# The row mask as part of the row maximum on VectorE, own step lists for the first and last batches and groups, and three tiles rotated by VectorE

## The diff under test

The mask becomes an f32 tile in SBUF. VectorE adds it while it takes the row maximum, in one instruction that also writes the masked, negated scores to SBUF; ScalarE takes the exponential from there, and the PSUM buffer is free as soon as the maximum is there. The mask matmuls are gone, and rows of over 512 keys are made in two equal pieces instead of 512 and a rest. The first and the last period of each phase have lists of their own that span several batches or groups, and all lists are ordered anew; in the feed-forward phase a group's later cycles stand up to one period earlier. VectorE makes the whole rotation of tiles 0, 2 and 3.

```diff
 scores, TensorE:
-                        at_least(pe, probs_ready, s - 1)
+                        at_least(pe, max_ready, s - 1)
...
-                        for at in range(0, keys, G * P):
-                            cols = slice(at, min(at + G * P, keys))
-                            mm = split_product(ps[:, cols], (q_hi[g][h][:, tile], q_lo[g][h][:, tile]),
-                                               (k_hi[n][:, cols], k_lo[n][:, cols]),
-                                               last=cols.stop < keys)
-
-                        mm = nc.tensor.matmul(ps[:, keys - P:keys], ident_b[:], mask_b[:],
-                                              start=False, stop=True)
+                        parts = -(-keys // (G * P))
+                        width = keys // parts
+                        for part in range(parts):
+                            at = part * G * P
+                            cols = slice(part * width, (part + 1) * width)
+                            mm = split_product(ps[:, at:at + width],
+                                               (q_hi[g][h][:, tile], q_lo[g][h][:, tile]),
+                                               (k_hi[n][:, cols], k_lo[n][:, cols]))
 scores, VectorE:
-                        dve.tensor_reduce(neg_max[:, u * G + k:u * G + k + 1],
-                                          scores_ps[k % 2][:, 0:keys], AX_X, ALU.max,
-                                          negate=True).then_inc(max_ready, 1)
+                        if k == 0:
+                            before = (u - 2) % len(UNITS)
+                            at_least(dve, p_turned, (bb - (u < 2)) * BATCH_STEPS
+                                     + FIRST_STEP[before] + STEPS[before])
+                        parts = -(-keys // (G * P))
+                        ps = scores_ps[k % 2][:].rearrange("p (a c) -> p a c", c=G * P)
+                        masked = probs[u % 2][:, k, 0:keys].rearrange("p (a c) -> p a c", a=parts)
+                        dve.tensor_tensor_reduce(out=masked, in0=ps[:, 0:parts, 0:keys // parts],
+                                                 in1=mask[:, T - keys:].rearrange(
+                                                     "p (a c) -> p a c", a=parts),
+                                                 scale=-1.0, scalar=-MASKED,
+                                                 op0=ALU.add, op1=ALU.min,
+                                                 accum_out=neg_max[:, u * G + k:u * G + k + 1]
+                                                 ).then_inc(max_ready, 1)
 scores, ScalarE:
-                        nc.scalar.activation(probs[u % 2][:, k, 0:keys], scores_ps[k % 2][:, 0:keys],
-                                             ACT.Exp, bias=neg_max[:, u * G + k:u * G + k + 1],
+                        tile = probs[u % 2][:, k, 0:keys]
+                        nc.scalar.activation(tile, tile, ACT.Exp, scale=-1.0,
+                                             bias=neg_max[:, u * G + k:u * G + k + 1],
                                              accum_out=row_sum[n][:, u * G + k:u * G + k + 1]
                                              ).then_inc(probs_ready, 1)
 project, VectorE:
+                        if bb * TILES + i in ROTATED_BY_VECTOR:      # (0, 2, 3)
...
+                            q_k = ps[:, 0:3 * HS]
+                            dve.tensor_tensor(halves_of(rope_first[:]), halves_of(q_k)[:, :, ::-1, :],
+                                              sin_of(i), ALU.mult).then_inc(first_products, 1)
...
+                            dve.tensor_tensor(pieces_of(q_k), pieces_of(q_k), cos_of(i),
+                                              ALU.mult).then_inc(first_products, 1)
...
+                            dve.tensor_tensor(rot[:, t, :], q_k, rope_first[:],
+                                              ALU.add).then_inc(first_rot_ready, 1)
 lists:
+    table = {FIRST_PERIOD: FIRST_BATCHES, LAST_PERIOD: LAST_BATCHES}.get(b, BATCH_PERIODS)
...
+FIRST_PERIOD, LAST_PERIOD = 1, B - 2
...
+    table = {FILLED: FIRST_GROUPS, EMPTYING: LAST_GROUPS}.get(n, PERIODS)
...
+FILLED, EMPTYING = 1, NGROUPS - 3
 PERIODS, TensorE:
-        ("h2", -2, 1), ("h3", -1, 0), ("h2", -3, 2), ("h3", -2, 1), ("turn", 0, 0), ("turn", 0, 1),
-        ("h3", -3, 2), ("dot", -1, 0), ("global", 0, 0), ("dot", -2, 1), ("global", 0, 1),
-        ("dot", -3, 2), ("global", 0, 2), ("product", 0, 0), ("spread", -1, 1), ("spread", -2, 2),
-        ("product", 0, 1), ("product", 0, 2), ("product", 0, 3), ("h2", 0, 0),
+        ("global", 1, 1), ("global", 1, 2), ("product", 1, 0), ("spread", 0, 1), ("spread", -1, 2),
+        ("product", 1, 1), ("product", 1, 2), ("product", 1, 3), ("h2", 1, 0), ("h2", 0, 1),
+        ("h2", -1, 2), ("h3", 1, 0), ("h3", 0, 1), ("h3", -1, 2), ("turn", 2, 0), ("turn", 2, 1),
+        ("dot", 1, 0), ("dot", 0, 1), ("global", 2, 0), ("dot", -1, 2),
```

More of the change, by code:

```diff
@@ new lines @@
+        ("turn_qk", 0, 0, 2), ("project", 0, 1, 1), ("turn_p", -1, 3, 1), ("scores", 0, 0, 0),
+        ("scores", 0, 0, 1), ("turn_p", -1, 3, 2), ("turn_p", -1, 3, 3), ("attend", -1, 3, 0),
+        ("turn_p", -1, 3, 4), ("attend", -1, 3, 1), ("turn_p", -1, 3, 5), ("attend", -1, 3, 2),
+        ("project", 0, 1, 2), ("project", 0, 1, 3), ("scores", 0, 0, 2), ("scores", 0, 0, 3),
+        ("attend", -1, 3, 3), ("scores", 0, 1, 0), ("turn_p", -1, 3, 6), ("attend", -1, 3, 4),
+        ("turn_p", -1, 3, 7), ("turn_p", 0, 0, 0), ("scores", 0, 1, 1), ("attend", -1, 3, 5),
@@ new lines @@
+        ("turn_p", 0, 0, 1), ("turn_p", 0, 0, 2), ("attend", -1, 3, 6), ("attend", -1, 3, 7),
+        ("scores", 0, 1, 2), ("scores", 0, 1, 3), ("turn_p", 0, 0, 3), ("turn_qk", 0, 1, 0),
+        ("turn_qk", 0, 1, 1), ("attend", 0, 0, 0), ("turn_qk", 0, 1, 2), ("attend", 0, 0, 1),
+        ("output", -1, 1, 0), ("attend", 0, 0, 2), ("attend", 0, 0, 3), ("turn_x", 1, 0, 0),
+        ("output", -1, 1, 1), ("turn_x", 1, 0, 1), ("scores", 0, 2, 0), ("output", -1, 1, 2),
+        ("scores", 0, 2, 1), ("output", -1, 1, 3), ("project", 1, 0, 0), ("scores", 0, 2, 2),
@@ new lines @@
+        ("turn_p", 0, 1, 0), ("project", 1, 0, 1), ("turn_p", 0, 1, 1), ("scores", 0, 2, 3),
+        ("project", 1, 0, 2), ("turn_p", 0, 1, 2), ("scores", 0, 3, 0), ("turn_p", 0, 1, 3),
+        ("attend", 0, 1, 0), ("attend", 0, 1, 1), ("attend", 0, 1, 2), ("attend", 0, 1, 3),
+        ("scores", 0, 3, 1), ("turn_p", 0, 2, 0), ("turn_p", 0, 2, 1), ("project", 1, 0, 3),
+        ("scores", 0, 3, 2), ("turn_p", 0, 2, 2), ("attend", 0, 2, 0), ("turn_p", 0, 2, 3),
+        ("turn_p", 0, 2, 4), ("scores", 0, 3, 3), ("turn_x", 1, 1, 0), ("attend", 0, 2, 1),
@@ L84 @@
[L84 to L95, removed]
@@ L96 @@
-        ("turn_qk", 1, 0, 0), ("turn_qk", 1, 0, 1), ("project", 1, 1, 0), ("turn_qk", 1, 0, 2),
-        ("close", 0, 2), ("project", 1, 1, 1), ("turn_p", 0, 3, 1),
+        ("scores", -1, 1, 0), ("close", -2, 3), ("turn_p", -1, 0, 3), ("turn_qk", -1, 1, 0),
+        ("turn_qk", -1, 1, 1), ("turn_qk", -1, 1, 2), ("scores", -1, 1, 1), ("turn_x", 0, 0, 0),
+        ("turn_x", 0, 0, 1), ("scores", -1, 1, 2), ("scores", -1, 1, 3), ("close", -1, 0),
+        ("project", 0, 0, 0), ("turn_p", -1, 1, 0), ("scores", -1, 2, 0), ("scores", -1, 2, 1),
@@ new lines @@
+        ("prepare", 0), ("project", 0, 0, 1), ("turn_p", -1, 1, 1), ("scores", -1, 2, 2),
+        ("project", 0, 0, 2), ("turn_p", -1, 1, 2), ("turn_p", -1, 1, 3), ("scores", -1, 2, 3),
+        ("close", -1, 1), ("turn_p", -1, 2, 0), ("turn_p", -1, 2, 1), ("project", 0, 0, 3),
+        ("scores", -1, 3, 0), ("turn_p", -1, 2, 2), ("turn_p", -1, 2, 3), ("turn_p", -1, 2, 4),
+        ("scores", -1, 3, 1), ("turn_x", 0, 1, 0), ("scores", -1, 3, 2), ("turn_x", 0, 1, 1),
+        ("scores", -1, 3, 3), ("turn_p", -1, 2, 5), ("turn_p", -1, 2, 6), ("turn_p", -1, 2, 7),
@@ new lines @@
+        ("turn_p", -1, 3, 0), ("project", 0, 1, 0), ("turn_qk", 0, 0, 0), ("turn_qk", 0, 0, 1),
+        ("turn_qk", 0, 0, 2), ("close", -1, 2), ("project", 0, 1, 1), ("turn_p", -1, 3, 1),
+        ("turn_p", -1, 3, 2), ("turn_p", -1, 3, 3), ("scores", 0, 0, 0), ("turn_p", -1, 3, 4),
+        ("turn_p", -1, 3, 5), ("scores", 0, 0, 1), ("project", 0, 1, 2), ("project", 0, 1, 3),
+        ("scores", 0, 0, 2), ("scores", 0, 0, 3), ("turn_p", -1, 3, 6), ("turn_p", -1, 3, 7),
+        ("turn_p", 0, 0, 0), ("turn_p", 0, 0, 1), ("turn_p", 0, 0, 2),
@@ L98 @@
     ],
     "vector": [
[L100 to L117, removed]
@@ L118 @@
-        ("prepare", 1, 3), ("output", 0, 0, 3), ("prepare", 1, 4), ("prepare", 1, 5),
-        ("turn_qk", 1, 0, 0), ("turn_qk", 1, 0, 1),
+        ("scores", 0, 0, 2), ("project", 0, 1, 2), ("scores", 0, 0, 3), ("project", 0, 1, 3),
+        ("scores", 0, 1, 0), ("turn_p", -1, 3, 6), ("turn_p", -1, 3, 7), ("scores", 0, 1, 1),
+        ("turn_p", 0, 0, 0), ("turn_p", 0, 0, 1), ("turn_p", 0, 0, 2), ("scores", 0, 1, 2),
```

(147 more changed lines are left out.)

408 lines of the change are left out of this document (324 added, 84 removed), and 3 rows, old and new, of the table LAST_GROUPS.

## The computation

```python
x = x + attention(layernorm(x))
x = x + ffn(layernorm(x))

# attention, per sequence and head (head size 128)
q, k, v = rope(xn @ Wq[h].T), rope(xn @ Wk.T), xn @ Wv.T
scores = where(causal, q @ k.T * HS ** -0.5, -inf)
out = softmax(scores) @ v          # heads side by side, then @ Wo.T

# ffn
gf = global_net(mean over tokens)
for _ in range(3):
    tf = sigmoid(gelu(gelu(gelu(out @ w1 + b1) @ w2 + b2) @ w3 + b3) @ w4 + b4)
    coupling = 0.1 + adaptive_range * (0.7 * gf + 0.3 * tf - 0.5) * 2.0
    out = out + coupling * twist(out)
```

## The kernel as it stood

| | us |
|---|---|
| median of 3 runs | 821.33 (816.77 to 824.09) |
| the profiled execution's own time | 823.53 |
| its span in the profile | 821.7 |
| TensorE matmuls busy | 769.9 (94%) |
| VectorE busy | 564.9 (69%) |
| ScalarE busy | 498.3 (61%) |
| GpSimd busy | 384.7 (47%) |
| TensorE idle before L755, until GpSimd has scaled the tiles | 18.2 (2 waits, the longest 10.8) |

### Its profile

How to read it: one execution, slowest core, us unless ns; L and a number is a source line. 1 busy time by engine, 2 the same in 40 slices (tenths; PEclk the granted TensorE clock), 3 DMA queues, 4 the chain that set the end, 5 groups by cost and what they waited for, 6 DMA issues and landing times. The chain is left out here.

```text
span 821.7 us, 13556 instructions
## 1 busy us (share of the span) xinstructions
PE 769.9 (94%) x4320; PEld 601.5 (73%) x4320; DVE 564.9 (69%) x1352; ACT 498.3 (61%) x1148; POOL 384.7 (47%) x476
## 2 busy tenths in 40 slices
PE   4689999999999999999999987999999999999982
PEld 3478888888888888888888874666656666665741
DVE  3577788778777887877887863357665656766554
ACT  2366556656565566665566634457786766767663
POOL 3757526725645464375267001245554444555321
PEclk9799999999999999999999998899999989999876
DMA  7000110111011011101100008100010000000011
GB/s 208 0 2 1 52 53 1 52 52 34 19 52 53 3 51 53 39 14 52 52 2 1 1 1 263 45 1 27 27 51 27 26 26 27 26 27 26 27 51 51
DMA packets 34740, 32.38 MB, mean 39 GB/s; under 512 B 3696, under 2 KB 34416, under 8 KB 34672
## 3 DMA queue, kind: packets, MB, share of 16 engines
q1 hardware_dynamic: 34672, 31.53, 12.0%
HBM read 16.85 MB, written 14.68 MB: 38 GB/s over the span
## 5 line engine op out<-in xcount | busy, mean ns | idle before, releaser
L381 POOL TENSOR_TENSOR rope_a<-x_all,cos_sb 128x384 f32<-128x384 f32 x60 | 61.3, 1022 | 187.9 <-ACT x_all L505 185.5
L552 ACT ACTIVATE x_all<-scores_ps,neg_max 128x384 f32<-128x384 f32 (+7 forms) x128 | 94.9, 744 | 52.4 <-DVE neg_max L671 52.0
L578 DVE TENSOR_TENSOR pT_lo<-bank,pT_hi 128x512 fp32r<-128x512 f32 x192 | 103.0, 552 | 23.5 <-ACT pT_hi L505 21.7
L505 ACT ACTIVATE pT_hi<-bank 128x512 fp32r<-128x512 f32 x192 | 89.8, 491 | 42.4 <-PE bank L823 40.4
L1318 PE MATMUL cycle_ps<-h,w_sb 128*128 128x512 f32 x192 | 93.5, 625 | 6.4 <-ACT h L1096 6.4
L671 DVE TENSOR_REDUCE neg_max<-scores_ps 128x1 f32<-128x384 f32 (+7 forms) x128 | 94.6, 750 | 6.7 <-PE scores_ps L796 6.5
L823 PE MATMUL bank<-ident,x_all 128*128 128x128 f32 x576 | 85.9, 274 | 1.7 <-DVE pT_lo L578 0.7
L823 PEld LDWEIGHTS bank<-ident,x_all 128*128 128x128 f32 x576 | 67.1, 140 | 11.3 <-DVE v_lo L578 1.2
L1145 DVE TENSOR_TENSOR x0T_lo<-made_ps,x0T_hi 128x512 fp32r<-128x512 f32 x32 | 20.6, 686 | 78.5 <-ACT x0T_hi L1061 78.5
L715 PE MATMUL scores_ps<-k_hi,q_hi 128*128 128x512 f32 (+1 forms) x192 | 73.6, 383 | 0.1
L715 PE MATMUL oT_ps<-pT_hi,v_hi 128*128 128x512 f32 x192 | 72.7, 379 | 0.0
(11 more groups left out here) (130 smaller groups left out, 2028.9 us busy)
## 6 DMA issues: line engine op xcount, KB each, us to landing
x_all<-x SPq DMA_DIRECT2D x16, 512.0 KB, 3.9
out<-x_all SPq DMA_DIRECT2D x16, 512.0 KB, 2.9
x<-x_all SPq DMA_DIRECT2D x12, 512.0 KB, 2.9
x_all<-x SPq DMA_DIRECT2D x6, 1024.0 KB, 6.8
x_all<-wqkv SPq DMA_DIRECT2D x1, 512.0 KB, 5.1
sin_sb<-sin_t SPq DMA_DIRECT2D x1, 512.0 KB, 7.0
cos_sb<-cos_t SPq DMA_DIRECT2D x1, 256.0 KB, 5.7
x<-wo SPq DMA_DIRECT2D x1, 256.0 KB, 5.4
```

The source lines that it names most:

```text
L381: engine.tensor_tensor(rope_a[:].rearrange("p (c d) -> p c d", d=HALF), qk[t].rearrange("p (c d) -> p c d", d=HALF), cos, ALU.mult).then_i ...
L505: return nc.scalar.activation(out, in_, ACT.Copy)
L552: nc.scalar.activation(probs[u % 2][:, k, 0:keys], scores_ps[k % 2][:, 0:keys], ACT.Exp, bias=neg_max[:, u * G + k:u * G + k + 1], accum_o ...
L578: return dve.tensor_tensor(out, whole, hi.bitcast(F32), ALU.subtract)
```

## Timing with the edit

The kernel now needs 3.2% less time.

The kernel after takes 794.49 us (793.85 to 796.32) against 821.62 us: a ratio of 0.968, with a 95% interval from 0.9633 to 0.9728. That is 27 us less, and the profiled executions differ by 29.7 us (821.7 and 792.0 us of span).

A forecast was written before the change was run, and what follows sets the result against it. The prediction took TensorE to bound the kernel wherever it is fed. From 821 us it took 10 us for attention, 8 us for the start and 10 us for the feed-forward phase, giving 793 us, range 772 to 814 us.

The forecast's parts named there:

- TensorE is the bound between 58 and 495 us, so only its work counts: Steady attention: TensorE's matmuls busy 432.67 of 437 us, VectorE 346 us; only less TensorE work or idle time shortens the run.
- Mask matmuls 8 us, equal pieces 2 us: Attention phase: removing 128 mask matmuls saves 0.04 to 0.1 us each, 8 us in all; equal score pieces save 2 us more.
- any change of operands: First matmul of the product behind a mask matmul: its longer 0.48 us was taken as usual after operands change.
- The earlier release of the score buffers brings nothing: Attention phase: freeing score buffers earlier gains nothing, since TensorE hardly waited there.
- Start 8 us, by the rotations and a list for the start: First 58 us: 22 us idle, 18.2 us of it waiting for GpSimd's scaling; moved rotations and a start list regain 8 us.
- Feed-forward phase 10 us at its start and its end: Feed-forward start (6 of 40 us idle) and end (19 of 44 us idle): 10 us counted for both.
- the chain of the last group stays: Feed-forward end: the last group's chain through three cycles remains, limiting the gain at start and end to 10 us.
- VectorE's fused instruction costs as much as the reduction: Attention phase, VectorE: the fused mask and maximum reads as many elements as the reduction, taken as equal to its 1,215 ns.
- The way to 840 us: Rival: fused instruction needs twice the reduction's time, VectorE grows to 441 us against TensorE's 433; slower by over 1%: 0.08.
- the attention term: Attention phase: 10 us saved on TensorE, 8 us from mask matmuls and 2 us from equal pieces.

## Review

### Why the prediction was right, and where its sizes were off

The prediction was 793 us as 821 - 10 - 8 - 10, and 794.49 us came out. The main cause of the outcome is work taken off TensorE in the attention phase, which TensorE bounds: with the 128 mask matmuls put back on it, and nothing else changed, the middle of that phase grew from 422.1 to 433.7 us and the kernel to 806.79 us; with the mask change put alone into the kernel before, with its old lists, that stretch shrank from 437.0 to 422.6 us and the kernel took 0.9796 of its time (0.975 to 0.9841).

- **TensorE is the bound between 58 and 495 us, so only its work counts.** Right. It was busy for 432.67 of 437 us before and for 416.33 of 422 us after, at a granted clock of 1.00; the stretch shrank with its work, while VectorE's busy time stayed at 347 us.
- **Mask matmuls 8 us, equal pieces 2 us.** The mechanism was right, the first size too small. The mask matmuls cost 11.6 us, 0.09 us each, near the upper end of the 0.04 to 0.1 us that the prediction gave; its 8 us took the middle. Ahead of a product of 512 columns the mask costs 0.04 us itself and 0.09 us more because the product's first matmul is held up (its follower starts after 0.32 us in place of 0.23 us), ahead of a transpose 0.07 us. Reading only the gap from the mask to the next start (0.04 us) misses the larger part, which shows one matmul later. The prediction put that longer first matmul down to any change of operands, which is too wide: in the kernel after, a product of 512 columns right behind the scores has its follower after 0.23 us, and only behind f32 transposes after 0.31 to 0.32 us. The equal pieces bring 2.3 us, measured by putting 512 and a rest back.
- **The earlier release of the score buffers brings nothing.** No run tried it by itself. The mask matmuls (11.6 us) and the pieces (2.3 us) leave 1 us of the 14.9 us to all else, the release and the new order of the lists together; and with the old lists the middle is as short as with the new ones (422.6 and 422.1 us).
- **Start 8 us, by the rotations and a list for the start.** The place was right, the size a little high: 5.8 us. With the three rotations given back to GpSimd, the first product with the values started at 51.4 us in place of 45.1 us, as late as before (50.9 us). So the new list without VectorE's rotations gains nothing in time there: TensorE's wait for the scaling was then 12.8 us in place of 18.2 us, but it waited 4.3 us for a rotation. That run loads GpSimd with four rotation instructions more than before, and the rotations alone with the old lists were not run, so only the two together are shown to bring the 5.8 us. Of the 18.2 us of waiting for the scaling, 10.8 us were the first wait, ahead of any rotation, and it stayed (10.9 us after).
- **Feed-forward phase 10 us at its start and its end.** The place was right and the size near, 8.9 us in the two traces compared, but the term was entered as idle time won back, under the premise that only less work or less idle time shortens the run, and that is not what happened. At the two ends together TensorE's idle time fell by 1.7 us (25.5 to 23.7 us); its busy time fell by 6.2 us (72.5 to 66.3 us) for as many matmuls, at a granted clock of 0.91 in place of 0.83 at the start and 0.80 in place of 0.73 at the end. Over the whole phase idle time rose by 4.5 us. Why the new order goes with more time at the higher clock is not shown. That the order brings the gain is: with the old list back the phase took 327.3 us again, before 327.5 us. Its size is less sure than 8.9 us: four traced kernels with the new lists took 316.4 to 322.8 us for the phase, three with the old list 325.6 to 327.5 us, one with the new periodic list alone 324.7 us, and by run times the old list costs some 6 us. The argument that the chain of the last group stays was too cautious: the end is 5 us shorter. The new periodic list brings this, not a list for the last groups: a run without lists of their own for the first and last groups kept the short end (53.8 us behind the last turned input, 53.6 us with them, 58.3 us with the old list). That list has each cycle of a group up to one period earlier, which fits, but no run tried this by itself.
- **VectorE's fused instruction costs as much as the reduction.** Right: 1,218 ns against 1,215 ns on 1,024 keys, though it reads the mask besides the scores, with 83 ns more for reading the maximum out. The way to 840 us needed twice that, and did not come; only 8 of its 19 us (441 less 433) follow from the rows of the trace, the rest was put in for waits.

That the total came out within 2 us is partly luck: the attention term was 5 us too small, the start 2 us and the feed-forward phase 1 us too large, and the last of these came near by another way than the one it was counted for.

### What to carry to other kernels

Where TensorE has no idle time, count what a small matmul costs until the stream behind it is back at its usual spacing, not only until the next start; here 0.04 us showed at once and 0.09 us one matmul later. Work of that kind can go to an engine that reads the same elements anyway and has time to spare: the mask cost VectorE, busy for 346 of 437 us before, some 83 ns a tile and freed 0.09 us a tile on the engine that sets the time. And look at every list of work for what stands ahead of the first step that the bounding engine waits for: with three rotations back in one queue with the scaling, the kernel lost 6 us at its start. Where a list of work is ordered anew, read the granted clock beside the idle time: in the feed-forward phase the time became shorter while the engine idled more.

### What the hardware showed that was not expected

- A matmul of 128 columns (f32 parts) holds up the next one for 0.11 to 0.12 us, about as long as one of 256 columns (0.12 us); only the first of three was quick, with 0.05 to 0.06 us behind a product of the same kind. So 640 columns are cheaper as two pieces of 320 (0.15 us a matmul, 15.10 us for 16 rows) than as 512 and 128 (16.65 us). The Trainium skill's page "TensorE: Matmul & The Clock Gate", section "LDWEIGHTS (loading the stationary operand)", gives the time of a weight load as its columns divided by 1.2, in ns, 107 ns for 128 columns. The trace's own records of the weight loads of the scores last 188 ns at the median, so page and trace differ, and that the 0.11 us is a wait for weights is not shown.
- VectorE's two-operand instruction with an accumulated minimum, one operand in PSUM and one in SBUF, leaves a second record of 83 ns behind each. The Trainium skill's page "VectorE: DVE Perf Modes", section "Two Vector instructions with no wait between them", says that an operation that also writes out its accumulator is two instructions, and this trace agrees.
- In the feed-forward phase, from the first spread of the third cycle to the last turned input, TensorE was busy for 99.8% of the time with the old list (229.23 of 229.6 us, 1,087 matmuls) and for 97.1% with the new one (222.01 of 228.6 us, 1,086 matmuls), at a granted clock of 0.96 in both. Over five kernels with the new list the stretch took 227.2 to 232.9 us, over three with the old list 229.6 us: the fuller engine was not the faster one.
